# Linear attention in a fused kernel: scores on row tiles, products regrouped, squares summed on GpSimd

## The chip, the cores and the metric

One core of a Trainium2 chip runs the whole program. Times are device microseconds of one execution on that core; a kernel's time is the median of its runs. The engines are TensorE (matmuls; its weight loads are shown as PEld), VectorE (DVE), ScalarE (ACT), GpSimd (POOL) and SyncE (SP), which here only starts transfers.

## The reference

The program is two layers. The first is linear attention with 16 heads of 32 channels over 2048 tokens, then a residual and a layer norm; the second is causal softmax attention and a mixture of experts. Only the first is touched by the change. Its core, per chunk of 128 tokens:

```python
def step(kv, qkv):                      # one chunk; q, k, v: [heads, 128, 32]
    inter = einsum('bhcd,bhde->bhce', q * q_decay, kv)
    scores = einsum('bhcd,bhsd->bhcs', q, k) * dmask
    intra = einsum('bhcs,bhse->bhce', scores, v)
    kv_new = r_C * kv + einsum('bhcd,bhce->bhde', k * k_decay, v)
    return kv_new, inter + intra
...
attn = attn * rsqrt(mean(attn ** 2) + eps) * rms_w     # over all 512 channels
x = layernorm(x + attn @ Wo)
```

q, k and v are x times a 512x512 weight; q and k are rotated first. All values are float32.

## The kernel before

`linear_attention` is the first of the program's code blocks. It takes the 2048 tokens in 16 chunks (`NT`) of 128; `step(c, b)` is one chunk, written once for every engine, with `b` the buffer. Each engine runs its own stream of instructions in order; they meet in semaphores (`wait_ge`, `then_inc`). `prev(engine, sem, c)` waits for what chunk c−1 has to have done. The work is pipelined by one chunk: in step c TensorE makes the projections of chunk c+1 between the parts of chunk c.

The order on TensorE in a step (`step`, from line 469) is:

1. `project(c+1, 0)`, the Q projection. `three_pass` writes a float32 product as three products of parts with fewer bits (fp32r), so a 512x512 projection is 12 matmuls of 128x128 by 512.
2. `score(c, b, (0, 1))`, then `project(c+1, 1)` (K), `score(c, b, (2, 3))`, `project(c+1, 2)` (V).
3. `attend(c, b)`: for each of four groups `j` of four heads, the product of the state `kv` with the decayed q (128x128), and on it four products of v with the scores, each 32 columns wide, in one quarter of the output's partitions. Then the new part of the state, `psU`, four matmuls.
4. the transposes of x for chunk c+2 and of the rotated q and k of chunk c+1.
5. `output(c, b)`: `att_sq`, the squares of the result, times a column of ones, which sums them over the channels (`psM`, four matmuls), then the 12 matmuls of the output projection (`psO`).

A float32 matmul that isn't in three parts shows as two weight loads and two matmuls in the trace, two passes.

The scores work with `q_diag` (lines 202, 519 and 599): the four heads of a group share the 128 rows, so q is copied into a block-diagonal tile of 128 rows by 4x128 columns, whose other blocks were set to zero once. One matmul of `kT[b][:, j, :]` with it then gives the scores of four heads. ScalarE and VectorE make two of the four copies each. `mask` (VectorE, line 605) multiplies each group's scores by the decay and the causal mask. Two banks (`psS`) hold the scores; they serve as `psO` and `psM` too:

```python
psO, psM = psS[0], psS[1]
```

ScalarE makes `att_sq` and `att_hi` from the result (line 527), VectorE `att_lo` (line 616), the state (lines 618 and 622), and after the output projection `y`, the layer norm and `x1` (lines 625 to 641), for which ScalarE takes the two roots (lines 532 and 534). GpSimd ages the state (`back`, line 703), makes `k_late` (`front`, line 695) and, in the first three steps, scales weights of the next block (`scale`). SyncE loads x two chunks ahead and stores `x1`; it also clears memory for a later block. Before the loop the weights are split into two parts (`weights`); Wo's only in step 0.

Of the kernel before, what the change touches and what calls it, by code (L numbers as in the profile page):

```python
# [30 lines left out]
P = 128  # L31
T = 2048
E = 512
H = 16
# [23 lines left out]
def shape_constants():  # L58
# [13 lines left out]
    d_mask = d_mask.astype(f).reshape(P, H * P)  # L72
# [90 lines left out]
def linear_attention(nc, g):  # L163
# [6 lines left out]
    with ctx:  # L170
# [40 lines left out]
        att_sq = sb("att_sq", [P, G, P])  # L211
        rms = sb("rms", [P, 4])
# [5 lines left out]
        psX = ps("psX", [P, KT, P])  # L218
# [37 lines left out]
        q_diag_ready = sem("q_diag_ready")  # L256
# [11 lines left out]
        att_sq_ready = sem("att_sq_ready")  # L268
        sq_done = sem("sq_done")
# [33 lines left out]
        with nc.Block() as block:  # L303

            @block.sync
            def _(sp):
# [38 lines left out]
                sp.wait_ge(zeroed, 3)  # L345
# [28 lines left out]
            def _(pe):  # L374
                def transposes_x(c, b, m):
                    pe.wait_ge(x_loaded[b], 32 * m)
                    prev(pe, xT_lo_ready, c)
                    prev(pe, xT_hi_ready, c)
                    for k in range(KT):
                        ins = nc.tensor.transpose(psX[:, k, :], x_in[b][:, k * P:(k + 1) * P], ident[:])  # L380
                    ins.then_inc(xT_done, 1)

                def project(c, n):
# [38 lines left out]

                def attend(c, b):
# [5 lines left out]
                    pe.wait_ge(scores_masked, G * (c + 1))  # L429
# [1850 lines left out]
```

## Time and profile before

| what | us |
|---|---|
| median of three runs | 2116.99 (2116.9 to 2121.38) |
| profiled execution: span from the first to the last instruction | 2118.2 |
| of it linear attention | about 0 to 369 |

The time of a run is taken outside the profiler, the span inside it; the profiled execution has no other time of its own than its span. Engines work beside each other, so their busy times don't add up.

### The profile page before, as it was taken

The numbers are of one execution on the slowest core, as the hardware profiler recorded it, in microseconds if no ns is written. First come the engines' busy times: TensorE is split into PE (matmuls) and PEld (weight loads), VectorE is DVE, ScalarE is ACT, GpSimd is POOL, SyncE is SP. The second block draws the span as 40 slices with busy tenths as digits, with TensorE's granted clock in tenths as the row PEclk, the third lists the DMA queues.
The fourth block names the chain that finished last, engine by engine and source line by source line (L and its number), as shares of the span: only waits on it lengthen the run. The fifth ranks groups of instructions, "written<-read, shape, count | busy, mean of one in ns | idle before, by whom it ended". The sixth has DMA issues, their size and how long they took to land. (4 is left out here: it accounts for less than half of the span.)

```text
span 2118.2 us, 29050 instructions
## 1 busy us (share of the span) xinstructions
PE 1879.7 (89%) x10208; PEld 1288.3 (61%) x10209; DVE 1062.2 (50%) x2021; ACT 739.7 (35%) x1074; POOL 576.2 (27%) x496
## 2 busy tenths in 40 slices
PE   6999998998599998998999968689999999999970
PEld 5777775897244443443444326467878877878760
DVE  5555555421467675666767417743341443241418
ACT  3222222432015543543545543233342343241311
POOL 2310100001216654665666755600000000000015
PEclk9999999999559997999999988889999999999995
DMA  5122122454560005006000028541331341331118
GB/s 200 54 72 70 55 94 91 144 176 156 123 139 11 7 20 130 11 1 150 6 6 11 11 84 289 216 146 36 148 125 62 145 150 49 133 144 39 33 61 278
DMA packets 106702, 205.22 MB, mean 97 GB/s; under 512 B 11648, under 2 KB 45568, under 8 KB 103424
## 3 DMA queue, kind: packets, MB, share of 16 engines
q1 hardware_dynamic: 82640, 126.41, 19.8%
q0 software_dynamic: 17792, 67.11, 8.6%
q10 hardware_dynamic: 6192, 10.69, 1.4%
q8 instruction: 45, 0.74, 0.1%
q14 instruction: 33, 0.27, 0.0%
HBM read 135.89 MB, written 68.16 MB: 96 GB/s over the span
## 5 line engine op out<-in xcount | busy, mean ns | idle before, releaser
L1311 DVE TENSOR_REDUCE sa_piece_max<-sa_psM 128x1 f32<-128x512 f32 (+3 forms) x640 | 376.0, 604 | 214.1 <-PE sa_psM L1179 133.9
L1277 POOL TENSOR_TENSOR sa_pair_sum<-sa_probs 128x512 f32<-128x512 f32 (+1 forms) x320 | 370.1, 1168 | 281.1 <-ACT sa_probs L1251 280.2
L1251 ACT ACTIVATE sa_probs<-sa_psS 128x1024 f32<-128x1024 f32 (+1 forms) x320 | 298.6, 941 | 407.2 <-PE sa_psS L1205 236.3
L1179 PE MATMUL sa_psM<-sa_k_st,sa_q_st 96*128 96x512 f32 (+3 forms) x640 | 294.4, 473 | 47.5 <-DMA sa_q_st<-q_hi_dram 28.8
L1179 PEld LDWEIGHTS sa_psM<-sa_k_st,sa_q_st 96*128 96x128 f32 x640 | 132.0, 208 | 250.1 <-DVE sa_piece_max L1311 188.6
L1200 PE MATMUL sa_psS<-sa_q_st,sa_k_st 97*128 97x512 f32 (+1 forms) x640 | 221.5, 420 | 21.2 <-DMA sa_q_st<-sa_shift 20.6
L2034 DVE TENSOR_TENSOR ex_inner<-ex_gate,ex_psU 128x512 f32<-128x512 f32 x72 | 49.3, 686 | 247.7 <-PE ex_psU L159 247.7
L1220 PE MATMUL sa_psO<-sa_probs,sa_v 128*32 128x512 f32 (+1 forms) x1280 | 159.5, 572 | 0.3 <-ACT sa_den L1258 0.3
L1200 PEld LDWEIGHTS sa_psS<-sa_q_st,sa_k_st 97*128 97x128 f32 x640 | 123.7, 202 | 50.5 <-DMA sa_q_st<-sa_shift 16.7
L2038 DVE TENSOR_TENSOR ex_innerT_lo<-ex_psT,ex_innerT_hi 128x512 fp32r<-128x512 f32 x72 | 46.3, 684 | 170.9 <-ACT ex_innerT_hi L1970 170.9
L1879 POOL DMA_DIRECT2D raw_g<-L_ffn_WgT_in x7 | 5.3, 761 | 457.8 <-DVE ex_lo_g L2024 457.8
L1920 PE MATMUL ex_psY<-ex_lo_d,ex_innerT_hi 128*128 128x512 f32 x288 | 116.0, 403 | 11.4 <-DVE ex_innerT_lo L2038 11.4
L157 PE MATMUL ex_psG<-ex_lo_g,ex_xT_hi 128*128 128x512 f32 x288 | 117.1, 407 | 8.2 <-DVE ex_xT_lo L2019 6.1
L159 PE MATMUL ex_psG<-ex_hi_g,ex_xT_lo 128*128 128x512 f32 x288 | 113.5, 394 | 0.0
L158 PE MATMUL ex_psG<-ex_hi_g,ex_xT_hi 128*128 128x512 f32 x288 | 113.1, 393 | 0.0
L1922 PE MATMUL ex_psY<-ex_hi_d,ex_innerT_lo 128*128 128x512 f32 x288 | 112.7, 391 | 0.0
L1921 PE MATMUL ex_psY<-ex_hi_d,ex_innerT_hi 128*128 128x512 f32 x288 | 112.3, 390 | 0.0
L159 PE MATMUL ex_psU<-ex_hi_u,ex_xT_lo 128*128 128x512 f32 x288 | 112.2, 390 | 0.0
L157 PE MATMUL ex_psU<-ex_lo_u,ex_xT_hi 128*128 128x512 f32 x288 | 112.0, 389 | 0.0
L158 PE MATMUL ex_psU<-ex_hi_u,ex_xT_hi 128*128 128x512 f32 x288 | 112.0, 389 | 0.0
L1329 DVE RECIPROCAL sa_inv<-sa_den 128x128 f32<-128x128 f32 x64 | 59.7, 940 | 54.0 <-ACT sa_den L1258 54.0
L1953 ACT CAST ex_xT_hi<-ex_psX 128x512 fp32r<-128x512 f32 x44 | 25.9, 590 | 170.4 <-PE ex_psX L1889 170.4
(254 smaller groups left out, 3571.8 us busy)
## 6 DMA issues: line engine op xcount, KB each, us to landing
raw_g<-L_ffn_WgT_in POOLq DMA_DIRECT2D x8, 2048.0 KB, 9.1
raw_u<-L_ffn_WuT_in POOLq DMA_DIRECT2D x8, 2048.0 KB, 9.8
raw_d<-L_ffn_WdT_in POOLq DMA_DIRECT2D x8, 2048.0 KB, 11.4
ex_x<-rows_dram SPq DMA_DIRECT2D x44, 256.0 KB, 2.6
outs_dram<-la_zeros SPq DMA_DIRECT2D x8, 1280.0 KB, 5.5
outs_dram<-ex_y ACTq DMA_DIRECT2D x36, 256.0 KB, 2.0
sa_k_st<-k_hi_dram SPq DMA_DIRECT2D x32, 256.0 KB, 10.8
sa_q_st<-q_hi_dram SPq DMA_DIRECT2D x32, 256.0 KB, 13.2
```

Of the source, the lines that this page charges most:

```text
L157: pe.matmul(out, lhs_hi[k], rhs_lo[k], start=(k == 0), stop=False)
L158: pe.matmul(out, lhs_hi[k], rhs_hi[k], start=False, stop=False)
L159: ins = pe.matmul(out, lhs_lo[k], rhs_hi[k], start=False, stop=(k == n - 1))
L1179: ins = nc.tensor.matmul(bank[:, 0:width], q_st[own][j][0:R, tile * P:(tile + 1) * P], k_st[own][j][0:R, p * QB:p * QB + width], start=Tru ...
L1200: ins = nc.tensor.matmul(slot[:, r, first:QB], k_st[b][j][:, kt * P:(kt + 1) * P], q_st[b][j][:, q * QB + first:(q + 1) * QB], start=True, ...
L1220: ins = nc.tensor.matmul(psO[j * D:(j + 1) * D, first:QB], v[own][:, 2 * i + r, j * D:(j + 1) * D], probs[i % 2][j][:, r, first:QB], start ...
L1251: nc.scalar.activation(probs[i % 2][j][:, :, first:QB], psS[u % 2][:, :, first:QB], ACT.Exp, scale=SCALE).then_inc(probs_ready, 1)
L1277: nc.gpsimd.tensor_tensor(pair_sum[i % 2][j][:, first:QB], probs[i % 2][j][:, 0, first:QB], probs[i % 2][j][:, 1, first:QB], ALU.add).then ...
L1311: nc.vector.reduce_max(piece_max[:, j, t, p:p + 1], psM[at % 2][:, 0:width], AX_X).then_inc(max_taken, 1)
L1920: nc.tensor.matmul(psY[:], innerT_hi[c][:, k, :], down_lo[:, n, :], start=(n == 0), stop=False)
L1921: nc.tensor.matmul(psY[:], innerT_hi[c][:, k, :], down_hi[:, n, :], start=False, stop=False)
L1922: ins = nc.tensor.matmul(psY[:], innerT_lo[c][:, k, :], down_hi[:, n, :], start=False, stop=(n == FC * KT - 1))
```

## The change

- The scores of a head are a matmul of its own: 32 rows of `kT` with the same 32 rows of the new `qT`, 128 columns, into one of four banks by its place `a` in the group. All 16 come in one piece between the Q and the K projection. `q_diag`, its four copies a step and its two clears are gone; ScalarE copies `qT` in one instruction.
- Four banks for scores take the place of two; `psU` moves into V's bank and `psX` into the third of the scores' banks, with waits for that.
- `mask` works by `a` instead of by `j`, after all scores.
- `attend` issues the four products with the state first, then the sixteen narrow ones.
- GpSimd adds the four groups of `att_sq` to one, in two instructions; one matmul with the ones follows, behind the output projection instead of ahead of it.

```diff
-    d_mask = d_mask.astype(f).reshape(P, H * P)
+    d_mask = d_mask.astype(f).reshape(P, G, HG, P).transpose(0, 2, 1, 3).reshape(P, H * P)
...
-        q_diag = [sb(f"q_diag{b}", [P, G, HG, P]) for b in range(2)]
+        qT = [sb(f"qT{b}", [P, G, P]) for b in range(2)]
         q_decT = [sb(f"q_decT{b}", [P, G, P]) for b in range(2)]
         kT = [sb(f"kT{b}", [P, G, P]) for b in range(2)]
-        scores = sb("scores", [P, G, HG, P])
...
         att_sq = sb("att_sq", [P, G, P])
+        sq_half = sb("sq_half", [P, G // 2, P])
+        sq_sum = sb("sq_sum", [P, P])
...
-        psX = ps("psX", [P, KT, P])
...
-        psS = [ps(f"psS{b}", [P, HG, P]) for b in range(2)]
+        psS = [ps(f"psS{a}", [P, G, P]) for a in range(HG)]
...
-        psU = ps("psU", [P, G, P])
...
-        psO, psM = psS[0], psS[1]
+        psU = psV
+        psO, psM, psX = psS[0], psS[1], psS[2]
...
+                    if not isinstance(c, int) or c >= 2:
+                        pe.wait_ge(scores_masked, HG * (c - 1))
                     for k in range(KT):
...
-                        prev(pe, q_diag_ready, c, HG)
+                        prev(pe, qT_ready, c)
                         prev(pe, q_dec_ready, c)
...
                         prev(pe, kT_ready, c)
+                    elif not isinstance(c, int) or c >= 2:
+                        pe.wait_ge(kv_masked, c - 1)
...
-                def score(c, b, groups):
-                    pe.wait_ge(q_diag_ready, HG * (c + 1))
+                def score(c, b):
+
+                    pe.wait_ge(qT_ready, c + 1)
                     pe.wait_ge(kT_ready, c + 1)
-                    for j in groups:
-                        if j >= 2:
-                            pe.wait_ge(scores_masked, G * c + j - 1)
-                        elif j == 0:
-                            prev(pe, y_ready, c)
-                        else:
-                            prev(pe, rms_root, c)
-                        nc.tensor.matmul(psS[j % 2][:].rearrange("p a b -> p (a b)"), kT[b][:, j, :],
-                                         q_diag[b][:, j, :, :].rearrange("p a b -> p (a b)"),
-                                         start=True, stop=True).then_inc(scores_done, 1)
-
-                def attend(c, b):
+                    prev(pe, y_ready, c)
...
                     pe.wait_ge(q_dec_ready, c + 1)
                     pe.wait_ge(kv_ready, c + 1)
-                    pe.wait_ge(scores_masked, G * (c + 1))
+                    for j in range(G):
+                        nc.tensor.matmul(psA[:, j, :], kv[:, j, :], q_decT[b][:, j, :], start=(j == 0), stop=False,
+                                         skip_group_check=True)
+                    pe.wait_ge(scores_masked, HG * (c + 1))
                     pe.wait_ge(v_copied, c + 1)
                     for j in range(G):
-                        nc.tensor.matmul(psA[:, j, :], kv[:, j, :], q_decT[b][:, j, :], start=True, stop=False,
-                                         skip_group_check=True)
                         for a in range(HG):
                             h = HG * j + a
                             ins = nc.tensor.matmul(psA[D * a:D * a + D, j, :], v[b][:, h * D:(h + 1) * D],
-                                                   scores[:, j, a, :], start=False, stop=(a == HG - 1),
+                                                   scores[:, a, j, :], start=False, stop=(j == G - 1),
                                                    skip_group_check=True)
                     ins.then_inc(att_done, 1)
                     pe.wait_ge(k_late_ready, c + 1)
-                    prev(pe, kv_masked, c)
+                    if more:
+                        pe.wait_ge(v_copied, c + 2)
+                    else:
+                        pe.wait_ge(kv_masked, c)
                     for j in range(G):
-                        ins = nc.tensor.matmul(psU[:, j, :], k_late[b][:, j * P:(j + 1) * P],
+                        ins = nc.tensor.matmul(psU[:, j * P:(j + 1) * P], k_late[b][:, j * P:(j + 1) * P],
                                                v[b][:, j * P:(j + 1) * P], start=True, stop=True)
                     ins.then_inc(kv_done, 1)
...
-                    pe.wait_ge(att_sq_ready, c + 1)
-                    for j in range(G):
-                        ins = nc.tensor.matmul(psM[:, 0, 0:2], att_sq[:, j, :], ones[:], start=(j == 0), stop=(j == G - 1))
-                    ins.then_inc(sq_done, 1)
...
                     three_pass(nc.tensor, psO[:].rearrange("p a b -> p (a b)"), [att_hi[:, k, :] for k in range(KT)],
...
+                    pe.wait_ge(sq_summed, c + 1)
+                    nc.tensor.matmul(psM[:, 0, 0:2], sq_sum[:], ones[:], start=True, stop=True).then_inc(sq_done, 1)
...
                 def step(c, b):
-                    for n in range(2):
-                        if comes(c, 1):
-                            project(c + 1, n)
-                        score(c, b, (2 * n, 2 * n + 1))
                     if comes(c, 1):
+                        project(c + 1, 0)
+                    score(c, b)
+                    if comes(c, 1):
+                        project(c + 1, 1)
                         project(c + 1, 2)
-                    attend(c, b)
+                    attend(c, b, comes(c, 1))
...
-                    act.wait_ge(zeroed, 2)
                     act.wait_ge(qT_done, c + 1)
-                    for a in range(HG // 2, HG):
-                        nc.scalar.copy(q_diag[b][D * a:D * a + D, :, a, :],
-                                       psQT[D * a:D * a + D, :].rearrange("p (g t) -> p g t", g=G)).then_inc(q_diag_ready, 1)
+                    nc.scalar.copy(qT[b][:].rearrange("p a b -> p (a b)"), psQT[:]).then_inc(qT_ready, 1)
...
+                    prev(act, sq_halved, c)
                     nc.scalar.activation(att_sq[:], psA[:], ACT.Square).then_inc(att_sq_ready, 1)
...
-                for b in range(2):
-                    nc.vector.memset(q_diag[b][:], 0.0).then_inc(zeroed, 1)
...
-                dve.wait_ge(zeroed, 2)
...
                     dve.wait_ge(qT_done, c + 1)
-                    for a in range(HG // 2):
-                        nc.vector.tensor_copy(q_diag[b][D * a:D * a + D, :, a, :],
-                                              psQT[D * a:D * a + D, :].rearrange("p (g t) -> p g t", g=G)).then_inc(q_diag_ready, 1)
-                    dve.wait_ge(q_diag_ready, HG * (c + 1))
+                    dve.wait_ge(qT_ready, c + 1)
                     nc.vector.tensor_tensor(q_decT[b][:].rearrange("p a b -> p (a b)"), psQT[:], qdec[:],
                                             ALU.mult).then_inc(q_dec_ready, 1)
 
                 def mask(c, b):
                     prev(dve, att_done, c)
-                    for j in range(G):
-                        dve.wait_ge(scores_done, G * c + j + 1)
-                        nc.vector.tensor_tensor(scores[:, j, :, :].rearrange("p a b -> p (a b)"),
-                                                psS[j % 2][:].rearrange("p a b -> p (a b)"),
-                                                dmask[:, j * HG * P:(j + 1) * HG * P], ALU.mult).then_inc(scores_masked, 1)
+                    dve.wait_ge(scores_done, c + 1)
+                    for a in range(HG):
+                        nc.vector.tensor_tensor(scores[:, a, :, :].rearrange("p a b -> p (a b)"),
+                                                psS[a][:].rearrange("p a b -> p (a b)"),
+                                                dmask[:, a * G * P:(a + 1) * G * P], ALU.mult).then_inc(scores_masked, 1)
...
-                    nc.vector.tensor_tensor(kv_new[:].rearrange("p a b -> p (a b)"), psU[:].rearrange("p a b -> p (a b)"),
+                    nc.vector.tensor_tensor(kv_new[:].rearrange("p a b -> p (a b)"), psU[:],
                                             same[:], ALU.mult).then_inc(kv_masked, 1)
...
+                def squares(c, b):
+
+                    pool.wait_ge(att_sq_ready, c + 1)
+                    nc.gpsimd.tensor_tensor(sq_half[:], att_sq[:, 0:G // 2, :], att_sq[:, G // 2:G, :], ALU.add).then_inc(sq_halved, 1)
+                    pool.wait_ge(sq_halved, c + 1)
+                    prev(pool, sq_done, c)
+                    nc.gpsimd.tensor_tensor(sq_sum[:], sq_half[:, 0, :], sq_half[:, 1, :], ALU.add).then_inc(sq_summed, 1)
+
                 def step(c, b):
                     back(c, b)
                     if comes(c, 1):
                         front(c + 1, 1 - b)
+                    squares(c, b)
```

## Rows read from the trace of the kernel before

**Rows 1.** The head of the page, profiled execution.

```profile
span 2118.2 us, 29050 instructions
```

**Rows 2.** Busy time by stretch (us; in brackets instructions; then granted clock, DMA).

```profile
core 0: us, PE busy (x) PEld busy (x) DVE busy (x) ACT busy (x) POOL busy (x), PEclk, DMA share, GB/s
32.00:60.00 28.00, 25.99 (x130) 19.07 (x129) 16.83 (x28) 9.28 (x14) 11.67 (x6) 0.87 0.00 1
60.00:340.00 280.00, 280.00 (x1642) 205.40 (x1641) 158.17 (x309) 73.58 (x144) 42.97 (x34) 1.00 0.20 67
```

**Rows 3.** Timeline of TensorE's matmuls in one steady step (start, length in us).

```profile
202.57 0.47 PE L157 MATMUL la_psQ<-la_wq_lo,la_xT_hi 128*128 128x512 f32 x1
...
205.44 1.88 PE L419 MATMUL la_psS<-la_q_diag,la_kT 128*128 128x512 f32 x4
...
211.91 0.40 PE L158 MATMUL la_psV<-la_wv_hi,la_xT_hi 128*128 128x512 f32 x1
...
214.24 0.40 PE L159 MATMUL la_psV<-la_wv_hi,la_xT_lo 128*128 128x512 f32 x1
214.48 0.39 PE L432 MATMUL la_psA<-la_q_decT,la_kv 128*128 128x128 f32 x2
214.79 0.43 PE L436 MATMUL la_psA<-la_scores,la_v 128*32 128x128 f32 x8
215.15 0.49 PE L432 MATMUL la_psA<-la_q_decT,la_kv 128*128 128x128 f32 x2
...
217.47 1.16 PE L443 MATMUL la_psU<-la_v,la_k_late 128*128 128x128 f32 x8
...
219.77 0.95 PE L453 MATMUL la_psS<-la_ones,la_att_sq 128*128 128x2 f32 x8
220.59 0.48 PE L157 MATMUL la_psS<-la_wo_lo,la_att_hi 128*128 128x512 f32 x1
...
223.50 0.47 PE L157 MATMUL la_psQ<-la_wq_lo,la_xT_hi 128*128 128x512 f32 x1
```

**Rows 4.** Groups by line, 0 to 420 us, weight loads (busy us, mean ns).

```profile
L419 PEld LDWEIGHTS la_psS<-la_q_diag,la_kT 128*128 128x128 f32 x128 | 24.1, 190 | 21.1 <-issue 18.1 <-DVE la_scores L609 0.2
...
L436 PEld LDWEIGHTS la_psA<-la_scores,la_v 128*32 128x32 f32 x512 | 10.1, 108 | 7.7
```

**Rows 5.** Timeline of the same step, weight loads and the other engines.

```profile
202.82 0.75 DVE L630 SCALAR_TENSOR_TENSOR la_y<-la_psS,la_rms,la_x_res 128x512 f32<-128x512 f32 x1 [0.33 <-PE la_psS L159]
...
217.47 0.97 PEld L443 LDWEIGHTS la_psU<-la_v,la_k_late 128*128 128x128 f32 x8 [0.20 <-issue]
...
217.61 0.60 ACT L527 ACTIVATE la_att_sq<-la_psA 128x512 f32<-128x512 f32 x1 [2.34 <-PE la_psA L436]
...
218.71 0.69 DVE L616 TENSOR_TENSOR la_att_lo<-la_psA,la_att_hi 128x512 fp32r<-128x512 f32 x1 [4.02 <-ACT la_att_hi L528]
...
220.81 1.29 POOL L705 TENSOR_TENSOR la_kv_old<-la_kv,la_kvdec 128x512 f32<-128x512 f32 x1 [4.99 <-DVE la_kv L622]
...
221.40 0.27 ACT L532 ACTIVATE la_rms<-la_psS,la_eps 128x1 f32<-128x1 f32 x1
...
222.66 0.69 DVE L602 TENSOR_TENSOR la_q_decT<-la_psQ,la_qdec 128x512 f32<-128x512 f32 x1
```

**Rows 6.** Timeline of the first step, 24 to 51 us.

```profile
26.04 1.38 DVE L599 COPY la_q_diag<-la_psQ 32x512 f32<-32x512 f32 x2
...
27.46 0.69 DVE L602 TENSOR_TENSOR la_q_decT<-la_psQ,la_qdec 128x512 f32<-128x512 f32 x1
...
32.71 1.88 PE L419 MATMUL la_psS<-la_q_diag,la_kT 128*128 128x512 f32 x4
...
39.76 1.42 DVE L591 TENSOR_TENSOR la_rope_prod<-la_qk,la_rope 128x256 f32<-128x256 f32 x4
...
49.22 1.50 PE L453 MATMUL la_psS<-la_ones,la_att_sq 128*128 128x2 f32 x8 [2.01 <-DVE la_wo_lo L658]
```

**Rows 7.** Timeline of the last step.

```profile
348.94 0.75 DVE L630 SCALAR_TENSOR_TENSOR la_y<-la_psS,la_rms,la_x_res 128x512 f32<-128x512 f32 x1 [0.51 <-PE la_psS L159]
...
355.54 0.46 PE L432 MATMUL la_psA<-la_q_decT,la_kv 128*128 128x128 f32 x2 [0.98 <-DVE la_scores L609]
```

More of the change, by code:

```diff
@@ L201, in linear_attention @@
         prod = sb("rope_prod", [P, 4, 2 * H, ROT])
-        q_diag = [sb(f"q_diag{b}", [P, G, HG, P]) for b in range(2)]
+        qT = [sb(f"qT{b}", [P, G, P]) for b in range(2)]
         q_decT = [sb(f"q_decT{b}", [P, G, P]) for b in range(2)]
         kT = [sb(f"kT{b}", [P, G, P]) for b in range(2)]
-        scores = sb("scores", [P, G, HG, P])
+        scores = sb("scores", [P, HG, G, P])
         kv = sb("kv", [P, G, P])
@@ L255, in linear_attention @@
         kT_done = sem("kT_done")
-        q_diag_ready = sem("q_diag_ready")
+        qT_ready = sem("qT_ready")
         q_dec_ready = sem("q_dec_ready")
@@ L268, in linear_attention @@
         att_sq_ready = sem("att_sq_ready")
+        sq_halved = sem("sq_halved")
+        sq_summed = sem("sq_summed")
         sq_done = sem("sq_done")
@@ L344, in _ @@
                     sp.dma_start(g.stage[n][:], g.ins[name].rearrange("(k p) n -> p k n", p=P)).then_inc(g.ffn_loaded[n], 16)
-                sp.wait_ge(zeroed, 3)
+                sp.wait_ge(zeroed, 1)
                 load(2, 0)
@@ L407, in transposes_qk, with attend @@
                     ins.then_inc(kT_done, 1)
-                def score(c, b, groups):
-                    pe.wait_ge(q_diag_ready, HG * (c + 1))
+                def score(c, b):
+                    pe.wait_ge(qT_ready, c + 1)
                     pe.wait_ge(kT_ready, c + 1)
-                    for j in groups:
-                        if j >= 2:
-                            pe.wait_ge(scores_masked, G * c + j - 1)
-                        elif j == 0:
-                            prev(pe, y_ready, c)
-                        else:
-                            prev(pe, rms_root, c)
-                        nc.tensor.matmul(psS[j % 2][:].rearrange("p a b -> p (a b)"), kT[b][:, j, :],
-                                         q_diag[b][:, j, :, :].rearrange("p a b -> p (a b)"),
-                                         start=True, stop=True).then_inc(scores_done, 1)
-                def attend(c, b):
+                    prev(pe, y_ready, c)
+                    prev(pe, rms_root, c)
+                    prev(pe, scores_masked, c, HG)
+                    for j in range(G):
+                        for a in range(HG):
+                            rows_of = slice(D * a, D * a + D)
+                            ins = nc.tensor.matmul(psS[a][:, j, :], kT[b][rows_of, j, :], qT[b][rows_of, j, :],
+                                                   start=True, stop=True)
+                    ins.then_inc(scores_done, 1)
+                def attend(c, b, more):
                     prev(pe, att_hi_ready, c)
@@ L428, in attend @@
                     pe.wait_ge(kv_ready, c + 1)
-                    pe.wait_ge(scores_masked, G * (c + 1))
+                    for j in range(G):
+                        nc.tensor.matmul(psA[:, j, :], kv[:, j, :], q_decT[b][:, j, :], start=(j == 0), stop=False,
+                                         skip_group_check=True)
+                    pe.wait_ge(scores_masked, HG * (c + 1))
                     pe.wait_ge(v_copied, c + 1)
                     for j in range(G):
-                        nc.tensor.matmul(psA[:, j, :], kv[:, j, :], q_decT[b][:, j, :], start=True, stop=False,
-                                         skip_group_check=True)
                         for a in range(HG):
@@ L606, in mask @@
                     prev(dve, att_done, c)
-                    for j in range(G):
-                        dve.wait_ge(scores_done, G * c + j + 1)
-                        nc.vector.tensor_tensor(scores[:, j, :, :].rearrange("p a b -> p (a b)"),
-                                                psS[j % 2][:].rearrange("p a b -> p (a b)"),
-                                                dmask[:, j * HG * P:(j + 1) * HG * P], ALU.mult).then_inc(scores_masked, 1)
+                    dve.wait_ge(scores_done, c + 1)
+                    for a in range(HG):
+                        nc.vector.tensor_tensor(scores[:, a, :, :].rearrange("p a b -> p (a b)"),
+                                                psS[a][:].rearrange("p a b -> p (a b)"),
+                                                dmask[:, a * G * P:(a + 1) * G * P], ALU.mult).then_inc(scores_masked, 1)
                 def back_a(c, b):
```

## The prediction

> **What bounds the kernel now.** I read the span first [rows 1]: the profiled execution spans 2118.2 us, 1.2 us over the median of the three runs (2116.99). The sum below is made against the span, and nothing is added around it; the result is then moved down by that 1.2 us. One code block alone is changed, the linear attention, so I looked next at the busy times by stretch [rows 2]. From 60 to 340 us, where its loop runs, TensorE's matmuls are busy 280.0 of 280 us at a granted clock of 1.00 (2.4 GHz), while VectorE is busy 158, ScalarE 74 and GpSimd 43. TensorE bounds the loop, and what shortens its own stream shortens the span, as long as no wait opens. From 32 to 60 us the clock is 0.87, so the first step is another case.
>
> Then I laid one steady step out on TensorE [rows 3]. It begins with the Q projection at 202.57 and repeats at 223.50: a period of 20.93 us. In it:
> - Q projection to the first two score matmuls: 205.44 − 202.57 = 2.87.
> - Four scores with the K and V projections among them: 214.48 − 205.44 = 9.04. Ten fp32r matmuls of V take 214.24 − 211.91 = 2.33, so 0.233 each and 2.80 for a projection of twelve. The scores then take 9.04 − 5.60 = 3.44: each is two passes of 512 columns, eight in all, 0.43 a pass.
> - Attention products: 217.47 − 214.48 = 2.99.
> - State update, transposes: 219.77 − 217.47 = 2.30.
> - Squares times ones: 220.59 − 219.77 = 0.82.
> - Output projection: 223.50 − 220.59 = 2.91.
>
> What stays is 2.87 + 5.60 + 2.30 + 2.91 = 13.68. What is changed is 3.44 + 2.99 + 0.82 = 7.25.
>
> **Scores.** Before, one matmul per group multiplies all 128 rows against a block-diagonal Q, three quarters of it zeros. Now each of 16 heads gets one matmul on its 32 rows with 128 columns: 32 passes instead of 8, a quarter as long. Done one behind the other nothing is won; all depends on whether four row tiles run at once. No row of the kernel before shows a row tile. The nearest are the column tiles of the attention products [rows 3]: eight passes, four on their own 32 columns at a time, are left 0.36 us after they begin (214.79 to 215.15), and that contains the change back to the full array. One behind the other they would need eight times what a full-array pass of 128 columns takes. That is 0.111: the eight weight loads of the state update take 0.97, of which the last is 0.19, so (0.97 − 0.19) / 7 [rows 4, 5]. Eight would be 0.89. So four column tiles do run at once, and I take the same for row tiles.
>
> A change of tiling costs something too. 2.99 us hold eight full passes and eight rounds of narrow ones, 16 × 0.111 = 1.78; the other 1.21 over four round trips is 0.30 each. The eight new rounds cost, at the least, 8 × 0.111 + 0.30 = 1.19. At the most of this case each round also waits for its weights: a load of 32 columns is 108 ns, one of 128 columns 190 [rows 4], and a row tile loads 128 columns; 8 × 0.190 + 0.30 = 1.82. I take 1.45, between them. It saves 1.99 (1.62 to 2.25).
>
> The loads of [rows 4] last 108 ns with 32 columns and 190 with 128, at 128 rows both. The Trainium skill (TensorE: Matmul & The Clock Gate, section LDWEIGHTS) has this as a rule, and it speaks against the change: a load's time goes by its columns, so one of 32 rows by 128 columns takes as long as a full one. By it, with the four loads of a round taken one at a time, the scores would cost what the rival "one at a time" gives below; by the column tiles, 1.45. The same page (section Packing small matmuls) reports 3.07 times for four row tiles of 512 columns; as an estimate, 32 × 0.111 / 3.07 + 0.30 = 1.46.
>
> **Attention products.** All eight full passes go first, then the 32 narrow ones, so three of four round trips vanish: 3 × 0.30 = 0.90. If leaving the narrow tiles isn't what the 0.36 contains, the narrow part keeps it: 8 × 0.111 + 4 × 0.36 = 2.33, and 0.66 is saved. I take 0.80.
>
> **Squares.** Eight passes become two behind the output projection: 2 × 0.111 and a little, 0.25; 0.57 is saved. GpSimd's two adds are new. It takes 1.29 for 128x512 [rows 5], so 0.65 and 0.35 for a half and a quarter, say 1.3 with gaps. The squares are ready at 217.61 + 0.60 = 218.21; 219.5 is 3 us ahead of the end of the output projection, and GpSimd lies idle 4.99 us there [rows 5]. If that cover is gone, TensorE's whole queue stands behind that one matmul, as does the next Q projection.
>
> The root and y now come after the output projection instead of beside it. Two more passes (0.22), the root (0.27) and a reciprocal of one column now lie between output and y: some 0.6 more. y then ends at about 204.2 instead of 202.82 + 0.75 = 203.57 [rows 5], and the scores that reuse its bank come at 205.44 in [rows 3]: covered by 1.2. The layer norm and the store behind it on SP's queue move by the same 0.6; the loads behind that store have the rest of the step. No DMA is added.
>
> **Waits that are added.** The state update waits for the copy of V, since it now shares V's bank. V's last matmul starts at 214.24 and ends within 0.4 [rows 3]; ScalarE takes 0.60 for such a bank [rows 5], so it is done near 215.3, and the update begins some 2.2 us after 214.48: covered by 1.4. All four masks wait for all scores, and take 4 × 0.69 behind them on VectorE, as its other operations of this size [rows 5]; the narrow products come 5.6 us of projections and 0.9 of full passes later: covered. The rotation, queued behind the masks, no longer waits for a second batch of scores. The transposes of x wait for masks long done. VectorE loses two copies of Q per step (1.38 for both in [rows 6]), ScalarE one, so the scaled Q, ended at 222.66 + 0.69 = 223.35 just before the next projection [rows 5], comes about a microsecond earlier in its step. The output projection waits for the low part, done at 218.71 + 0.69 = 219.40 [rows 5]; without the squares it could start at 219.77: covered by 0.3, the thinnest of all. Later changes of tiling are in the 0.30. These edits I cost at nothing.
>
> **Sum.** A step saves 1.99 + 0.80 + 0.57 = 3.36 (17.6 instead of 20.93). Fourteen steps follow from the first output projection to the last but one: 47.0.
>
> The first step is bound elsewhere. Its Q projection waits for the scaled Q (27.46 + 0.69 = 28.15), behind two copies of 1.38 that go: 1.35 earlier [rows 6]. Then TensorE rests 2.01 until 49.22 for Wo's low part, which VectorE makes behind the rotation; that starts at 39.76, behind the fourth mask [rows 6]. Now the K copy sets it: scores done at 32.71 − 1.35 + 1.45 = 32.8, K 2.8 later, its copy 0.7: 36.3. That is 3.5 earlier; the squares there (1.50) go from the front of the output, and the low part of the products, now exposed, takes 0.7 back: about 4. In that stretch the clock may also fall less, as TensorE rests 1.35 less before the Q projection: up to 1.5 more, since the projection there took 32.71 − 28.15 = 4.56 against 2.87 in a steady step.
>
> The last step has no projection to hide in. Its products begin at 355.54, 5.85 after y (348.94 + 0.75), having waited 0.98 for the masks [rows 7], and take 2.99: 8.8. Now scores and the norm's own work on VectorE, 2.2 after y, and four masks, 2.8, lead to the narrow part, 1.2: 6.3 with gaps. The later root takes 0.6 of these 2.5 back twice: about 1.
>
> Together 47 + 4 + 1 = 52: 2118.2 − 52 = 2066, and 2065 on the runs' scale. The other stages run the same instructions, shifted.
>
> **Rivals.**
> - Forecast: four row tiles at once. With the best values (1.19, 0.90, 1.5 of clock) 14 × 3.72 + 6.5 = 58.6, so 2058; with the worst (1.82, 0.66) 14 × 2.85 + 3 = 43, so 2074. Chance 0.62.
> - Loads exposed: four tiles at once, but a round's loads start only when the last round has streamed, 0.190 + 0.111 = 0.30 a round: 8 × 0.30 + 0.30 = 2.7; the step saves 2.1, 14 × 2.1 + 4 = 33.4: 2084. For it: the narrow groups are longer than two passes of 0.111. Against: full passes follow each other at 0.111 though a load lasts 190. Values between this and the forecast are counted here. Chance 0.20.
> - One at a time: the change does not do what it says. 32 × 0.111 + 0.30 = 3.85; the step saves 0.96: 13.4 + 3 = 16: 2101. Against: the column tiles. Chance 0.11.
> - Slower: one at a time and each load exposed, 32 × 0.30 + 0.30 = 9.9, which costs the step 5.1 more: 14 × 5.1 − 1 = 70: 2187. It decides from 3.44 + 0.80 + 0.57 = 4.81 in the scores, 0.14 us a pass. Against: the spacing of 0.111. Chance 0.05.
> - GpSimd late: it shares its queue with the weight scaling of the first three steps. Each microsecond over its cover of 3 costs 14; it would have to be 6.4 us late to give back the step's gain. Chance 0.02, and 2080 as a value.
>
> **How the numbers follow.** The likeliest gives 2065, its own range 2058 to 2074. The forecast and the exposed loads, 0.82 together, reach from 2058 to 2084; I open the low end to 2056 for the clock in the first step. Faster by over 0.2% (4.2 us, about what a measurement of this kernel can tell from no change) is every case but the slower one and a little of "one at a time" and of GpSimd: 0.93; within 0.2% 0.02; slower 0.05.
>
> **What would show it.** TensorE's steady period near 17.6 with matmuls still busy all of it; the 32 score passes in 1.2 to 1.8; one block of full products, one of narrow ones, together about 2.2; two square passes directly behind the output without an idle gap; GpSimd's sums done before the output ends; the first output at about 46.5. Wrong would make it: score passes 0.1 us apart instead of in fours, an idle gap ahead of the square matmul, the scores waiting for y, or the output projection waiting for its low part.

## The result and the profile after

The changed kernel took 2058.37 us (median of four runs, 2050.73 to 2060.62) against 2119.18 (four runs) of the kernel before: recorded ratio 0.9697, 95% interval 0.9672 to 0.9722. On the scale of the forecast that is 0.9697 × 2116.99 = 2052.9 (2047.6 to 2058.1), so the gain is 64 us where 52 were forecast, and the 61 of the range's low end were not enough. The recorded ratio is not the quotient of the two medians: they lie 60.8 apart, 0.9713. The runs vary by up to 10 us, and the interval reaches into the range; the trace, where the linear attention itself ends 64.0 earlier, shows the miss more clearly.

The profiled execution of the changed kernel took 2060.62 by the clock that times the runs; the head of its page, against [rows 1], has the span from the first to the last instruction:

```profile
span 2058.9 us, 29589 instructions
```

Busy time by stretch, columns as in [rows 2] (TensorE's matmuls first, then its loads, VectorE, ScalarE, GpSimd, then granted clock, DMA):

```profile
24.00:34.00 10.00, 8.73 (x67) 6.83 (x66) 4.12 (x8) 2.48 (x5) 1.80 (x2) 1.00 0.75 271
...
44.00:48.00 4.00, 4.00 (x14) 3.13 (x13) 2.12 (x3) 0.00 (x0) 4.00 (x3) 0.57 0.00 0
50.00:280.00 230.00, 230.00 (x1915) 190.63 (x1913) 142.04 (x287) 66.47 (x134) 59.82 (x62) 1.00 0.24 82
293.00:297.00 4.00, 3.62 (x24) 2.87 (x17) 1.98 (x3) 1.07 (x2) 1.18 (x2) 0.58 1.04 382
```

TensorE still bounds the loop: 230 of 230 us from 50 to 280, at a clock of 1.00. Near the ends of the stage the clock is at its lower level (1.2 GHz) for a part of two stretches, 44 to 48 and 293 to 297; both follow a rest of TensorE, shown below.

One steady step on TensorE, as [rows 3] (start, length):

```profile
183.97 0.28 PE L468 MATMUL la_psS<-la_ones,la_sq_sum 128*128 128x2 f32 x2
184.11 0.48 PE L157 MATMUL la_psQ<-la_wq_lo,la_xT_hi 128*128 128x512 f32 x1
...
187.09 1.17 PE L426 MATMUL la_psS<-la_qT,la_kT 32*128 32x128 f32 x32
188.19 0.51 PE L157 MATMUL la_psK<-la_wk_lo,la_xT_hi 128*128 128x512 f32 x1
...
193.89 1.06 PE L437 MATMUL la_psA<-la_q_decT,la_kv 128*128 128x128 f32 x8
194.88 1.08 PE L444 MATMUL la_psA<-la_scores,la_v 128*32 128x128 f32 x32
195.89 1.16 PE L454 MATMUL la_psV<-la_v,la_k_late 128*128 128x128 f32 x8
...
198.11 0.48 PE L157 MATMUL la_psS<-la_wo_lo,la_att_hi 128*128 128x512 f32 x1
...
201.00 0.28 PE L468 MATMUL la_psS<-la_ones,la_sq_sum 128*128 128x2 f32 x2
201.14 0.48 PE L157 MATMUL la_psQ<-la_wq_lo,la_xT_hi 128*128 128x512 f32 x1
```

The period is 201.14 − 184.11 = 17.03; it was 20.93, and 17.57 was forecast. Split at the same places as before: Q projection 2.98, scores (193.89 − 187.09) − 5.60 = 1.20, products 2.00 (0.99 full, 1.01 narrow), state update and transposes 2.22, output projection 2.89, squares 0.14.

Weight loads by line, 0 to 420 us, and the other engines in the same step, as [rows 4] and [rows 5]:

```profile
L426 PEld LDWEIGHTS la_psS<-la_qT,la_kT 32*128 32x128 f32 x512 | 15.8, 186 | 7.1 <-issue 7.1
L444 PEld LDWEIGHTS la_psA<-la_scores,la_v 128*32 128x32 f32 x512 | 13.0, 110 | 4.1 <-DVE la_scores L610 2.3
```

```profile
184.84 0.75 DVE L631 SCALAR_TENSOR_TENSOR la_y<-la_psS,la_rms,la_x_res 128x512 f32<-128x512 f32 x1
...
197.13 0.69 DVE L617 TENSOR_TENSOR la_att_lo<-la_psA,la_att_hi 128x512 fp32r<-128x512 f32 x1 [2.92 <-ACT la_att_hi L535]
...
197.51 0.46 POOL L715 TENSOR_TENSOR la_sq_sum<-la_sq_half 128x128 f32<-128x128 f32 x1
```

A load of a row tile lasts 186 ns, and yet 32 passes with 32 loads take 1.10 (187.09 to 188.19). One behind the other, 32 such loads would take 5.95, and 32 passes at 0.111 would take 3.55; so in each round of four tiles the loads run side by side, and the matmuls too. The added waits cost nothing here: y ends at 185.59, 1.5 ahead of the scores; the low part at 197.82, 0.29 ahead of the output projection; GpSimd's sums at 197.97, 3.0 ahead of their matmul.

The first step, against [rows 6], and the last, against [rows 7]:

```profile
24.98 0.68 DVE L603 TENSOR_TENSOR la_q_decT<-la_psQ,la_qdec 128x512 f32<-128x512 f32 x1
25.80 0.47 PE L157 MATMUL la_psQ<-la_wq_lo,la_xT_hi 128*128 128x512 f32 x1 [1.27 <-DVE la_q_decT L603]
28.76 1.17 PE L426 MATMUL la_psS<-la_qT,la_kT 32*128 32x128 f32 x32
...
40.30 2.29 DVE L659 TENSOR_TENSOR la_wo_lo<-stage,la_wo_hi 128x2048 fp32r<-128x2048 f32 x1 [2.04 <-ACT la_wo_hi L548]
43.34 0.47 PE L157 MATMUL la_psS<-la_wo_lo,la_att_hi 128*128 128x512 f32 x1 [3.31 <-DVE la_att_lo L617]
...
287.81 1.17 PE L426 MATMUL la_psS<-la_qT,la_kT 32*128 32x128 f32 x32 [1.55 <-DVE la_y L631]
288.91 1.16 PE L437 MATMUL la_psA<-la_q_decT,la_kv 128*128 128x128 f32 x8
292.21 1.08 PE L444 MATMUL la_psA<-la_scores,la_v 128*32 128x128 f32 x32 [2.15 <-DVE la_scores L610]
```

The first y starts at 48.65 instead of 56.20 (−7.55), the last at 299.86 instead of 363.86 (−64.0). Between them, the first fourteen steps from y to y are 54.5 shorter together (3.90 each, but 4.03 the first and 3.64 the last of them), and the one behind them, the last step, is 1.92 shorter. So the linear attention ends 64.0 earlier; the span is only 59.3 shorter, mainly because softmax attention, whose instructions are the same, lasts 738.1 instead of 732.7 us in this execution.

### The profile page after: what moved, and what is told of

The parts are those of the page before. It is cut to its first block and busy times, and to the rows that moved or that the text cites. A ratio compares the mean times of both kernels' runs of the same rounds, so it can differ in the third digit from the quotient of the medians.

```text
span 2058.9 us, 29589 instructions
## 1 busy us (share of the span) xinstructions
PE 1822.6 (89%) x10496; PEld 1272.6 (62%) x10497; DVE 1038.7 (50%) x1987; ACT 729.2 (35%) x1058; POOL 594.2 (29%) x528
```

## The experiments

The table gives for each kernel the steady step, the issue of the last store of linear attention ("end"), the last step from y to y, the length of softmax attention, and the median time with its ratio to the kernel before on the same chip.

| kernel | step | end | last step | softmax | time | ratio (95%) |
|---|---|---|---|---|---|---|
| before | 20.93 | 366.81 | 14.93 | 732.7 | 2119.18 | |
| after | 17.03 | 302.81 | 13.01 | 738.1 | 2058.37 | 0.9697 (0.9672–0.9722) |
| again | 17.03 | 304.11 | 13.03 | 733.4 | 2058.71 | 0.9701 (0.9672–0.9731) |
| again_2 | 17.03 | 303.06 | 12.79 | 733.0 | 2059.99 | 0.9722 (0.9707–0.9737) |
| products_by_group | 18.02 | 320.43 | 16.65 | 733.0 | 2077.36 | 0.9794 (0.977–0.9819) |
| squares_ahead | 17.69 | 311.64 | 11.63 | 737.7 | 2068.39 | 0.9748 (0.9723–0.9774) |
| squares_behind | 17.69 | 314.22 | 13.56 | 737.7 | 2070.6 | 0.9771 (0.9753–0.9789) |
| scores_alone | 18.68 | 333.68 | 19.35 | 737.5 | 2087.51 | 0.983 (0.98–0.986) |
| one_tile_row | 18.66 | 330.85 | 15.71 | 738.5 | 2089.02 | 0.9856 (0.9811–0.99) |
| scores_twice | 17.92 | 316.99 | 12.52 | 737.0 | 2072.56 | 0.9778 (0.9746–0.981) |
| scores_split | 17.43 | 311.80 | 12.89 | 737.8 | 2064.2 | 0.9741 (0.9718–0.9763) |
| late_first_q | 17.03 | 307.38 | 13.03 | 733.3 | 2060.7 | 0.9722 (0.9689–0.9755) |
| slow_squares | 18.64 and 19.16 in turn | 332.33 | 14.78 | 733.3 | 2089.66 | 0.9859 (0.9819–0.9898) |
| wo_early | 17.03 | 297.04 | 11.98 | 737.4 | 2052.88 | 0.9688 (0.9675–0.9702) |

### again and again_2: the same kernel

No edit.

> The changed kernel once more, with nothing edited, beside the three edits that follow. Both theories: linear attention ends at 302.8 again, within 0.3 us, and its steady step lasts 17.03. If the total lies elsewhere between 2049 and 2062, the difference lies in the softmax attention, with its low-clock stretch at about 930 to 950 us (23.9 us long in the profiled execution, 10.2 before), and not in the changed code. If instead the 5.4 us that softmax attention took longer belong to the change, that stage lasts 738 again and the total is 2058 to 2061.

> The changed kernel, nothing edited, on the chip of the version above, so that the two can be set side by side: linear attention ends at 302.8 to 304.1, step 17.03. Softmax attention lasts 733 or 738 us (both lengths were seen, for one and the same instructions), so the total is 2049 to 2054 with the one and 2056 to 2061 with the other.

Softmax attention, whole and at one place, in the first profile of the changed kernel and then in "again" (columns as above):

```profile
460.00:1198.00 738.00, 663.11 (x3728) 305.43 (x3728) 446.13 (x789) 313.71 (x353) 404.13 (x344) 0.89 0.20 47
920.00:960.00 40.00, 32.44 (x156) 15.81 (x154) 20.46 (x33) 13.48 (x16) 14.49 (x13) 0.70 0.35 79
```

```profile
461.00:1195.00 734.00, 657.99 (x3728) 302.00 (x3728) 445.10 (x789) 313.86 (x353) 404.45 (x344) 0.90 0.20 47
920.00:960.00 40.00, 31.63 (x180) 15.27 (x180) 24.16 (x41) 15.44 (x18) 19.47 (x18) 0.91 0.44 100
```

The same 3728 matmuls, 738 or 733 us, and the granted clock of 920 to 960 is 0.70 or 0.91. The profiles of all kernels of the table fall near one of the two lengths (732.7 to 733.4, or 737.0 to 738.5), whichever edit was made in the linear attention. So the 5 us that the first profile seems to give back don't belong to the change. The end moved by 1.3 in "again", where 0.3 was expected: its first rotated q reaches TensorE at 24.78 instead of 23.50, still ahead of the loop (23.97 in again_2). Parts of the change are therefore read from the step, which repeats within 0.01.

### products_by_group, squares_ahead, scores_alone: the parts

```diff
# products_by_group
-for j in range(G):
-    nc.tensor.matmul(psA[:, j, :], kv[:, j, :], q_decT[b][:, j, :], ...)
 for j in range(G):
+    nc.tensor.matmul(psA[:, j, :], kv[:, j, :], q_decT[b][:, j, :], ...)
     for a in range(HG):
# squares_ahead (scores_alone: both)
+for j in range(G):
+    ins = nc.tensor.matmul(psM[:, 0, 0:2], att_sq[:, j, :], ones[:], ...)
 three_pass(nc.tensor, psO[:]...
-nc.tensor.matmul(psM[:, 0, 0:2], sq_sum[:], ones[:], ...)
```

> The changed kernel with the attention products in the old order (per group one product with the state, then four narrow ones), so one change of tiling per group instead of one in all. My reading of the traces (a round trip between tilings costs 0.33, 0.092 on entering, 0.024 on the first narrow round, 0.111 on leaving and 0.103 on the first full pass behind it): the step goes from 17.03 to 18.02, linear attention ends 15 to 16 us later, at about 318. The prediction's taken value of 0.80 for the three trips: step 17.83, end at about 315.5. If leaving the narrow tiles cost nothing (its 0.66): step 17.69, end at 313.4.

> The changed kernel with the squares as they were: four matmuls of 128 rows with two columns each (eight passes) ahead of the output projection, no sums on GpSimd. My reading of the traces (what the squares cost the step went from 0.82 to 0.14, as the load of the one square matmul hides behind the 512-column matmuls of the output): the step goes from 17.03 to 17.71, and with 14 steps linear attention ends 9 to 10 us later. The prediction's 0.57: 8 us later. Rival: the gain is the output projection's own earlier start in the first step and not the passes; then the steady step keeps 17.03 and only the first step changes, by 1 to 2 us.

> The two edits above together, which leaves of the change the row-tiled scores (and with them the block-diagonal copies gone and the banks moved). If the parts add up: step 17.03 + 0.99 + 0.68 = 18.70, so 2.23 a step under the 20.93 of before, 31 us over 14 steps, and with the earlier first step linear attention ends at about 326 to 328, against 366.8 before. Prediction: scores save 1.99 a step, step 18.94, 28 us over 14 steps. If the parts don't add up (one hides a cost of the other), the step differs from 18.70 by over 0.1.

Undoing one part adds 0.99, the other 0.66, and both together 1.65, their sum; the steady step is what changes, not only the first output, so the rival in squares_ahead falls. What remains of the 3.90 belongs to the scores: 20.93 − 18.68 = 2.25. In scores_alone they take 1.21 of the step, and every other part keeps its length of before to 0.04.

The end in products_by_group is 17.6 later, not 15 to 16, and in scores_alone at 333.7, not 326 to 328. The steps don't hold it, the last step does (16.65 and 19.35). There the parts don't add up: against 13.01 one edit costs 3.64, the other gives back 1.38 (the root comes earlier), and both together cost 6.34. TensorE's first product in the last step and the stretch around it, products_by_group, then the products and the output projection of scores_alone:

```profile
306.39 0.76 PE L439 MATMUL la_psA<-la_q_decT,la_kv 128*128 128x128 f32 x2 [3.40 <-DVE la_scores L609]
```

```profile
304.00:313.00 9.00, 6.61 (x46) 4.21 (x47) 2.29 (x5) 1.07 (x2) 0.58 (x1) 0.50 0.95 319
```

```profile
316.00:329.00 13.00, 12.05 (x64) 8.97 (x65) 2.94 (x6) 1.33 (x3) 0.00 (x0) 0.51 0.82 282
```

By group, all products wait for the masks; TensorE rests 3.40 and comes back at the lower level of its clock (0.50). In the changed kernel the full products fill a part of that time, and the rest is 2.15. The new order is worth 3.64 there, against 0.99 for its changes of tiling in a steady step. In scores_alone the clock stays at the lower level for most of the output projection as well (0.51 from 316 to 329), which goes with its still longer last step; why it stays there longer was not tried.

### squares_behind: number or place

The edit is that of squares_ahead, but with the four matmuls behind `three_pass`.

> The changed kernel with the four square matmuls of before (eight passes of two columns, no sums on GpSimd), but behind the output projection, where the changed kernel has its one. It tells what saved 0.68 a step there, the fewer passes or the place. If it is the number of passes, each as long as its weight load can be spaced, about 0.11: 0.14 + 6 x 0.11 = 0.80 for the eight, so the step is 17.03 + 0.66 = 17.69. If it is the place (the loads hide behind the 512-column matmuls ahead of them): the first two passes hide, and with more of them hidden the step stays under 17.35.

TensorE in one step of squares_behind:

```profile
207.90 0.95 PE L469 MATMUL la_psS<-la_ones,la_att_sq 128*128 128x2 f32 x8
208.71 0.48 PE L157 MATMUL la_psQ<-la_wq_lo,la_xT_hi 128*128 128x512 f32 x1
```

Eight passes take 0.81 in either place, and the step is 17.69 in both. It is the number: six passes fewer at 0.11.

### scores_twice, one_tile_row, scores_split: what the scores cost

```diff
# scores_twice
-for j in range(G):
+for j in (0, 1, 2, 3, 0, 1, 2, 3):
     for a in range(HG):
# one_tile_row
-for j in range(G):
-    for a in range(HG):
+for a in range(HG):
+    for j in range(G):
# scores_split
-score(c, b)
+score(c, b, (0, 1))
 project(c + 1, 1)
+score(c, b, (2, 3))
 project(c + 1, 2)
```

> The changed kernel with all score matmuls issued twice, the second time over the first: eight more rounds of four row tiles per step and no further change of tiling, so the price of a round measured by itself. My theory: 8 x 0.112 = 0.90 a step, step 17.93, linear attention ends 13 to 14 us later (fourteen steps and the last two). Prediction's middle value (1.45 - 0.30) / 8 = 0.144 a round: 1.15, 17 us later. Loads exposed, 0.30 a round: 2.4 a step, 36 us later.

> The changed kernel with the two loops over the score matmuls exchanged: the four groups of one place a, so the four matmuls on the same 32 rows, follow each other, instead of the four places, on four different sets of 32 rows. Same matmuls, same banks, same result. My theory (the gain comes from four row tiles streaming side by side, so it needs neighbours on different rows): 32 passes one behind the other at 0.111 and one round trip of 0.33, about 3.9 in place of 1.2; the step goes from 17.03 to about 19.7, and linear attention ends some 38 us later. Rival: a matmul on 32 rows is cheaper by itself, however it is ordered: the step keeps 17.03. A second rival: on the same rows each load is exposed as well, 0.19 + 0.11 = 0.30 a pass: 9.9, step 25.7, 121 us later.

> The changed kernel with the 32 score passes in two pieces, groups 0 and 1 ahead of the K projection and groups 2 and 3 behind it, as before: no pass more, but one more change to row tiles and back in each step, and the masks, which wait for all scores, start 2.8 later. The price of one change of tiling by itself: by products_by_group (0.99 for three) 0.33, by what is left of 1.20 once eight rounds of 0.112 are taken off 0.30; so the step is 17.33 to 17.36 and linear attention ends 4 to 5 us later. Rival: a change to row tiles costs nothing next to 512-column matmuls, whose length hides it: 17.03 to 17.1. Rival: the masks come too late for the narrow products: over 17.6, with a wait of TensorE for the masks.

scores_twice issues every score matmul twice. Its scores and the K projection behind them:

```profile
196.40 2.07 PE L426 MATMUL la_psS<-la_qT,la_kT 32*128 32x128 f32 x64
198.40 0.50 PE L157 MATMUL la_psK<-la_wk_lo,la_xT_hi 128*128 128x512 f32 x1
```

2.00 instead of 1.10: eight more rounds cost 0.90, 0.112 each, and the step grows by 0.89, 0.111 each. The four loads of a round, 186 ns each, are wholly hidden. This settles the disputed term.

The same place in one_tile_row:

```profile
202.62 2.81 PE L426 MATMUL la_psS<-la_qT,la_kT 32*128 32x128 f32 x32
205.36 0.50 PE L157 MATMUL la_psK<-la_wk_lo,la_xT_hi 128*128 128x512 f32 x1
```

2.74 instead of 1.10, so the gain does come from neighbours on different rows; a matmul on 32 rows isn't cheaper by itself. But 3.9 was expected, and 38 us in the end where 28 came. In the trace's records the passes on one set of rows are 0.111 apart, but for the first two (0.213), and the first pass of the next place starts 0.554 behind that of the one before, when three passes of that one are still to come. So the last three of eight overlap with the next place: the last set starts at 3 × 0.554 = 1.66, its eighth pass 0.88 later, at 2.55, and from there to the K projection it is 0.20, as in the changed kernel. My theory had no overlap between places; that part of it fell. Why it is three passes was not tried.

scores_split, the two pieces with the projections K and V behind them:

```profile
211.18 0.73 PE L426 MATMUL la_psS<-la_qT,la_kT 32*128 32x128 f32 x16
211.84 0.50 PE L157 MATMUL la_psK<-la_wk_lo,la_xT_hi 128*128 128x512 f32 x1
...
214.84 0.73 PE L426 MATMUL la_psS<-la_qT,la_kT 32*128 32x128 f32 x16
215.50 0.50 PE L157 MATMUL la_psV<-la_wv_lo,la_xT_hi 128*128 128x512 f32 x1
```

One more change to row tiles and back costs 0.40: the two pieces take 0.22 more than one (2 × 0.66 against 1.10), and the projections beside them the other 0.18. That is a little over the expected 0.33 to 0.36; the 512-column matmuls hide none of it. The end is 9.0 later, not 4 to 5: 14 × 0.40 = 5.6; 1.7 in the first step, where the masks, and behind them Wo's low part, come later and the output projection waits 4.84 instead of 3.31; and 1.6 ahead of the loop, where the transposes of q start at 25.14 instead of 23.50. In the steady step TensorE doesn't wait for the masks, so that rival falls too.

### late_first_q: the clock in the first step

```diff
+if isinstance(c, int) and c == 0:
+    for a in range(HG // 2):
+        nc.vector.tensor_copy(spare[D * a:D * a + D, :, :], psQT[D * a:D * a + D, :]...)
 dve.wait_ge(qT_ready, c + 1)
```

> The changed kernel with two more copies of 32x512 on VectorE ahead of the first decayed q alone (into a spare tile), as the two copies into the block-diagonal tile stood there before: the first Q projection then waits about 1.38 longer. If the first step's further gain comes from the clock (1.2 GHz level in 29.1 to 32.5 before, full speed there after, TensorE having rested 2.5 less): the clock falls again in that projection, and the first output starts 1.4 + 1.3 to 1.7 = about 3 later. If the clock's fall there was due to something else: 1.4 later or less, and the projection keeps 2.9 to 3.0. The steady step is 17.03 in either.

The copies, the first Q projection and the scores, and the stretch of that projection:

```profile
25.62 1.36 DVE L606 COPY la_spare<-la_psQ 32x512 f32<-32x512 f32 x2
27.84 0.47 PE L157 MATMUL la_psQ<-la_wq_lo,la_xT_hi 128*128 128x512 f32 x1 [2.66 <-DVE la_q_decT L608]
32.34 1.17 PE L427 MATMUL la_psS<-la_qT,la_kT 32*128 32x128 f32 x32
```

```profile
28.00:33.00 5.00, 5.00 (x32) 3.80 (x35) 0.00 (x0) 0.51 (x1) 0.00 (x0) 0.66 0.62 224
```

TensorE rests 2.66 instead of 1.27 ahead of the projection, and the clock falls: 4.50 for the projection instead of 2.96, as before the change (32.71 − 28.30 = 4.41, 2.70 of rest). The first y, counted from the transposes of q, comes 3.9 later for 1.4 of copies: 1.54 of that in this projection, and about 1.0 in the first output projection, of which a larger part now runs at the lower level.

### slow_squares: the cover of GpSimd's sums

```diff
 pool.wait_ge(att_sq_ready, c + 1)
+for n in range(4):
+    nc.gpsimd.tensor_tensor(spare[n][:], att_sq[:], att_sq[:], ALU.add)
```

> The changed kernel with four more adds of 128x512 on GpSimd (into spare tiles) ahead of the sums of the squares, 4 x 1.29 = 5.2 us a step: how much cover the sums have behind the output projection. My theory (the sums are ready 3.0 us before the square matmul wants them): about 2.2 us late in each step, the step goes from 17.03 to about 19.2, and linear attention ends some 32 us later. Rival: the square matmul's wait costs nothing because TensorE's queue has slack elsewhere in the step: no change. Rival: the sums are on the path already: 5.2 a step, 75 us.

```profile
194.77 4.48 POOL L714 TENSOR_TENSOR la_spare<-la_att_sq 128x512 f32<-128x512 f32 x4 [1.36 <-ACT la_att_sq L535]
...
200.02 0.45 POOL L718 TENSOR_TENSOR la_sq_sum<-la_sq_half 128x128 f32<-128x128 f32 x1
200.52 0.38 PE L469 MATMUL la_psS<-la_ones,la_sq_sum 128*128 128x2 f32 x2 [1.28 <-POOL la_sq_sum L718]
201.36 0.47 PE L157 MATMUL la_psQ<-la_wq_lo,la_xT_hi 128*128 128x512 f32 x1 [0.45 <-issue]
```

The four adds took 4.48, not 5.2. TensorE then waits 1.28, so the cover is 4.48 − 1.28 = 3.2. The step grows by 1.87 on average (one step of 20.67 left out), more than the wait of 1.28, which is the same in every steady step. In every second step 0.84 us pass from the square matmul to the next projection instead of 0.14, of them 0.45 in which TensorE waits for nothing that the profile shows; in the others it is 0.31. The end is 29.5 later. The cover is real, and a late sum costs more than its lateness.

### wo_early: a faster version

```diff
# VectorE, front: ahead of the first masks (moved out of weights(3))
+for k in range(KT):
+    nc.vector.tensor_scalar(g.stage[3][:, k, :], g.stage[3][:, k, :], rmsw[:, k:k + 1], None, ALU.mult)
# VectorE, step (ScalarE likewise, ahead of front_b)
 mask(c, b)
+if isinstance(c, int) and c == 0:
+    weights(3)
 if comes(c, 1):
     rotate(c + 1, 1 - b)
-if isinstance(c, int) and c == 0:
-    weights(3)
# TensorE, output
+if not comes(c, 1):
+    square_sum()
 three_pass(nc.tensor, psO[:]...
+if comes(c, 1):
+    square_sum()
```

> A version meant to be faster than the changed kernel. Wo's scaling moves on VectorE ahead of the first masks, its high part ahead of ScalarE's first copy of Q, its low part ahead of the rotation; in the last step alone the square matmul goes ahead of the output projection. If the first output projection starts late in the changed kernel only because its low part stands behind Wo's split on VectorE (3.3 us idle there, and 44.5 to 47.9 us at the 1.2 GHz level behind that rest): the rest goes, the clock stays up, the first y comes about 5 us earlier relative to the first projection, the last step is 0.6 shorter, and linear attention ends some 5 us earlier. Rival: the rotation, now behind Wo's low part, delays the transposes of the rotated q and k, and the rest only moves there: under 2 us. The steady step keeps 17.03 in both.

First step of wo_early, and TensorE's clock there:

```profile
32.76 2.28 DVE L660 TENSOR_TENSOR la_wo_lo<-stage,la_wo_hi 128x2048 fp32r<-128x2048 f32 x1
...
40.14 0.48 PE L157 MATMUL la_psS<-la_wo_lo,la_att_hi 128*128 128x512 f32 x1
...
43.17 0.48 PE L157 MATMUL la_psQ<-la_wq_lo,la_xT_hi 128*128 128x512 f32 x1
```

```profile
36.00:50.00 14.00, 14.00 (x131) 11.68 (x130) 10.04 (x19) 5.66 (x10) 9.66 (x8) 1.00 0.10 25
```

The rest of 3.31 is gone, the clock stays at full speed (2.4 GHz), and the output projection takes 3.03 instead of 4.57. The first y comes 5.1 earlier counted from the transposes of q, the last step is 0.8 to 1.0 shorter, and the end is 6.0 earlier than in again_2. The rotation has room. The runs take 2052.88 us against 2059.99 of the changed kernel on the same chip, and the intervals of the two ratios don't meet. The four moves were made together, so how much each gives is not shown.

## Why the prediction came out too small

- **What bounds the kernel** held: TensorE is busy all of the loop, and what left its stream left the span.
- **Scores, the step that failed most: the price of a round.** Four row tiles run at once, as taken from the column tiles. But between 1.19 and 1.82 I took 1.45, and so put in 0.26 of the 0.63 us that waiting loads would cost; they don't wait. scores_twice gives 0.112 a round, the 0.111 of the lower bound. The scores saved 2.25 (scores_alone), not 1.99: 0.26 a step, 3.6 us. The Trainium skill (TensorE: Matmul & The Clock Gate, section LDWEIGHTS) says that a load of 32 rows takes as long as one of 128, and the trace agrees: 186 ns against 190. By loads one at a time the scores would have taken 3.85. Four in a round at 0.112 show that they are not taken one at a time.
- **Products.** 0.99 saved, 0.80 taken, and 0.90 the best. products_by_group shows 0.33 a trip. My 0.30 came from spreading 1.21 over four trips, but the last trip's end lies in the first pass of the state update, which I counted with what stays. The Trainium skill (TensorEngine Tiling (Array Packing), section Key Properties) says that a change of tiling mode drains the engine; the trace has the price of a change there and back, 0.33 here and 0.40 in scores_split, and no run shows how much of it is the drain.
- **Squares.** Two passes cost 0.14, not 0.25: no extra is to be paid behind the output projection. 0.66 saved where 0.57 was taken. The cover of 3 was right (3.2 in slow_squares).
- These three are 0.26 + 0.19 + 0.09 = 0.54 a step: 3.90 instead of 3.36, 7.6 us over fourteen steps, most of the miss of 12.
- **First step.** 7.55 came, 4 taken. Of that, 1.07 is luck: the transposes of q are that much earlier than before in this profile, but the same kernel doesn't repeat it (0.2 later than before in "again", 0.6 earlier in again_2). From there to the first y it is 6.5: the copies that go give 1.44 (1.35 forecast); the clock in the Q projection 1.45, which I had named but left out of the likeliest value; scores to output projection 3.29 (2.65 in the sum of 4); the output projection itself 0.69, as less of it runs at the lower level, which I had not counted; and the later root takes 0.38 back. late_first_q shows that the rest ahead of the projection brings the clock down.
- **Last step.** 1 forecast, 1.92 came. The way from y to the end of the narrow products, forecast to shrink from 8.8 to 6.3, took 5.6, with 2.15 of waiting for the masks left; what goes back behind it, 1.3, is about what was forecast.
- **The edits costed at nothing** were that in the steady step: the low part has 0.29 of cover (0.3 forecast), y 1.5 (1.2). In the last step both open, as nothing lies ahead of them: the scores wait 1.55 for y, the output projection 0.38 for the low part.
- **The range.** Its best case, 58.6, had the scores right (1.19) and still fell 5.4 short of the 64.0, of which 1.07 is the luck named above: it had no bound for the squares or the last step, the products' 0.90 was not their best, and the first step had no term for the output projection. Each of the five terms missed to the same side.

## What to carry to other kernels

Where a bound rests on several small unknowns, measure one by itself before taking the middle: issuing a block twice gave the price of a round as 0.112 by its place in the step and 0.111 by the step itself. Count changes of tiling, not only passes: each cost 0.33 to 0.40 us here. Where TensorE rests early or late in a stage, price the clock behind the rest as well: 1.4 us of delay cost 3.9, and taking a rest away gave 5.1.

## What was not expected of the hardware

- Row tiles overlap also where neighbours share their rows: with eight passes in a row on each, the next set starts 0.554 behind the one before, when three of its passes are still to come (one_tile_row).
- The same softmax attention, not touched, lasts 733 or 738 us, with the granted clock of one place at 0.91 or 0.70. What decides it stays open.
- A wait of 1.28 ahead of a small matmul cost the step 1.87 on average (slow_squares); 0.45 us in every second step follow without a cause that the profile shows.
